# Rotary attention: first-pass tiles dealt to the steps in twos

## The chip, the cores and the metric

One Trainium2 chip, and one NeuronCore of it. The metric is the device time of one execution of the whole program in microseconds (us); the number that counts is the median over runs. Five engines work side by side, each through its own queue in order: TensorE (PE; its weight loads are listed as PEld), VectorE (DVE), ScalarE (ACT), GpSimd (POOL) and SyncE (SP), which issues most transfers. They meet at semaphores. Matmul results go to eight PSUM banks of 512 float32 columns.

## The reference

The input is 4 sequences of 1024 tokens with 128 features. The program computes a block of four residual layers; the change lies in the first of them:

```
x = x + attention_a(layernorm(x))    # rotary, 16 heads of 8 features, causal softmax over 1024 keys
x = x + ffn(layernorm(x))            # quantised weights, silu gate
x = x + attention_b(layernorm(x))    # 16 heads of 64, a learned bias by distance
x = x + ffn(layernorm(x))
```

Attention a, for one head: `att = softmax(mask(q k^T / sqrt(8)))`, `out = att v`, with q and k rotated by position.

## The kernel before

**Units.** The 4 x 16 heads of attention a are worked through in 16 units of four heads each (`UNITS`, `G4`). The queries and keys of a unit's heads 0 and 2 lie in partitions 0 to 63 of a buffer (`stack`), those of heads 1 and 3 in partitions 64 to 127. So a matmul of an even head uses one half of TensorE's rows and one of an odd head the other half.

**First pass.** It finds the largest score of every query row. The causal triangle of one head is cut into nine *tiles* of 512 columns, one PSUM bank each, so a unit has 36 (`TILES`). Two of the nine are made of diagonal blocks: there a matmul with the identity (L792, all rows of the array) first writes the mask into the bank, and four 128-column score matmuls (L794) add to it. Below such a tile is called a *masked* tile. The other seven are plain score matmuls: four blocks of 128 columns, two of 256, or one of 512. VectorE reduces every tile to row maxima (L734). The tiles go round a ring of three banks: tile n may be written once the reduction of tile n-3 is done (L790). After the last one VectorE joins the maxima (L740), GpSimd cuts them into three bfloat16 parts (L636 to L642), TensorE transposes these (L846), ScalarE negates them (L710), and SP copies them into the unit's buffer by two transfers (L579). There they are three further rows of the query, against keys' rows of ones, so that the scores of the second pass come out with the maximum already taken off.

**Second pass.** It runs in 12 *steps* (`SECOND_PASS`): steps 0 to 3 for the first 512 queries, steps 4 to 11 for the others, each with one block of 128 keys. Queries ahead of the keys are left out, so the steps have 512, 384, 256, 128, then 512 five times, then 384, 256 and 128 columns. A step has four score matmuls, one a head (L816), the exponentials of these on ScalarE (L696), the zeroing of the diagonal block on GpSimd (L618; steps 0 to 3 and 8 to 11), and the *product* with the values (L832, four heads side by side), which TensorE issues one step late. Scores go round a second ring of four banks. After the product issued in steps 1 and 5 the sums of the half before are transposed (L840), and after that of step 8 the row maxima (L846).

**Where the two passes meet.** TensorE's order within a step is fixed by hand: a place for first-pass tiles stands behind each of the four score matmuls, and the product (of the step before) ends the step.

```
IN_A_STEP = (0, "place", 1, "place", 2, "place", 3, "place", "product")
```

Places 0 and 2 take tiles of odd heads, places 1 and 3 those of even heads, so that a tile runs in the row half that the score matmul ahead of it doesn't use. `interleave()` says how many tiles stand at each of the 48 places; `first_pass_order()` says which. The tiles of unit u+2 begin at step 7 of unit u (`LATER`) and end at step 6 of unit u+1; what is left in unit 0's own prologue is `EARLY`, the number of tiles that stand ahead of unit 0's first step. The last two units have fewer: unit 14 has tiles in steps 0 to 6 only, unit 15 none. VectorE's queue takes the reductions in the same order.

Of the kernel before, what the change touches and what calls it, by code (L numbers as in the profile page):

```python
# [20 lines left out]
P = 128  # L21
B, T, D = 4, 1024, 128
NT = B * T // P
CH = 512
# [430 lines left out]
SECOND_PASS = [(qc, kt, max(0, kt * P - qc * CH)) for qc in range(T // CH) for kt in range((qc + 1) * TPC)]  # L455
STEPS = len(SECOND_PASS)
DIAG_STEPS = [s for s, (qc, kt, _) in enumerate(SECOND_PASS) if kt >= qc * TPC]
TILES = G4 * len(FIRST_PASS)
# [8 lines left out]
SLOTS_1 = IN_A_STEP.count("place")  # L467
# [3 lines left out]
MAX_T = LATER + 1  # L471


def interleave():

    weight = [CH - off + P for _, _, off in SECOND_PASS for _ in range(SLOTS_1)]
    order = list(range(LATER * SLOTS_1, STEPS * SLOTS_1)) + list(range(LATER * SLOTS_1))
    out, at, seen, taken = [None] * len(weight), 0, [0, 0], [0, 0]  # L480
    for place in order:
        half = 1 - place % 2
        seen[half] += weight[place]
        upto = -(-TILES // 2 * seen[half] // sum(weight[1 - half::2]))
        out[place] = (at, at + upto - taken[half])
        at += upto - taken[half]
        taken[half] = upto
    return order, out


PLACE_ORDER, PLACES = interleave()


# [1416 lines left out]
```

## Time and profile before

| | us |
|---|---|
| runs | 1828.10, 1828.19, 1830.68 |
| median | 1828.19 |
| the profiled execution's own time | 1829.18 |
| its span in the profile | 1827.4 |

The span runs from the first to the last instruction of the program; the 1.8 us around it belong to the profiled execution's own time. That execution stands 1.0 us above the median of the runs. The rotary attention takes some 420 us of the span, from about 104 to 525 us; its units 1 to 13 go by at one period, to a hundredth of a microsecond.

### The profile page before, as it was taken

The page shows a single profiled execution, that of the slowest core. Times are in us where ns is not written, and L with a number is a line of the kernel's source. Part 1 is how long each engine was busy: PE and PEld are TensorE (multiplying, and loading weights), DVE is VectorE, ACT ScalarE, POOL GpSimd, SP SyncE. Part 2 cuts the span into 40 slices and gives each one's busy share as a digit, 9 for nine tenths or more (in the row PEclk, how much of TensorE's full clock was granted, in tenths as well). Part 3 has the DMA queues.
Part 4 walks back from the last instruction along what each step waited for, and adds up shares of the span by engine and source line. Part 5 has one row for each costly group of instructions (what it writes and reads, how often), then busy time and mean ns, then how long its engine had stood idle before and what let it go on. Part 6 is the DMA issues. An engine that isn't in the chain of part 4 may idle for free. (4 is left out here: it accounts for less than half of the span.)

```text
span 1827.4 us, 35195 instructions
## 1 busy us (share of the span) xinstructions
PE 1737.2 (95%) x11897; PEld 941.2 (52%) x11897; DVE 1235.7 (68%) x3009; ACT 1112.9 (61%) x2607; POOL 612.8 (34%) x955
## 2 busy tenths in 40 slices
PE   6799999999988899999999999999999999999888
PEld 3333333333334456666666666666666666666543
DVE  6888888888637666666666666666666666666564
ACT  5448888888863366566566566566566666666422
POOL 6613332333332233333333333333333333333311
PEclk9779999999999999999999999999999999999999
DMA  4501111111101100000000000000000000000011
GB/s 126 159 2 46 42 37 39 46 45 34 31 28 43 43 11 13 24 13 13 24 13 13 24 13 13 24 13 12 25 12 13 24 13 13 24 13 13 20 41 41
DMA packets 57152, 54.62 MB, mean 30 GB/s; under 512 B 7570, under 2 KB 50354, under 8 KB 56982
## 3 DMA queue, kind: packets, MB, share of 16 engines
q1 hardware_dynamic: 56566, 51.18, 9.7%
q8 instruction: 97, 1.59, 0.4%
q10 hardware_dynamic: 416, 1.25, 0.2%
q14 instruction: 73, 0.60, 0.1%
HBM read 36.84 MB, written 11.56 MB: 26 GB/s over the span
## 5 line engine op out<-in xcount | busy, mean ns | idle before, releaser
L1542 POOL TENSOR_SCALAR room<-room,b_rden 128x256 f32<-128x256 f32 (+7 forms) x512 | 374.9, 745 | 721.4 <-DVE b_rden L1630 721.4
L1576 ACT ACTIVATE room<-room,b_neg_max 128x256 f32<-128x256 f32 (+7 forms) x512 | 393.9, 772 | 246.9 <-DVE b_neg_max L1623 246.9
L1623 DVE CUSTOM_DVE_ANT_0 room<-ps,band 128x256 f32<-128x256 f32 (+7 forms) x512 | 359.9, 754 | 151.3 <-PE ps L1731 106.0
L734 DVE TENSOR_REDUCE row_max<-ps 128x1 f32<-128x512 f32 (+2 forms) x576 | 357.5, 683 | 48.0 <-PE ps L794 45.6
L696 ACT ACTIVATE probs<-ps 128x512 f32<-128x512 f32 (+3 forms) x768 | 317.1, 508 | 54.3 <-PE ps L816 46.5
L1740 PE MATMUL ps<-identf,room 128*128 128x128 f32 x2304 | 316.1, 280 | 11.4 <-ACT pair_qk L1566 1.8
L1740 PEld LDWEIGHTS ps<-identf,room 128*128 128x128 f32 x2304 | 252.8, 141 | 108.8 <-issue 56.5
L1731 PE MATMUL ps<-pair_qk 64*128 64x512 f32 (+3 forms) x1536 | 292.6, 506 | 2.8 <-DVE b_neg_max L1623 2.8
L1640 DVE COPY probsT<-ps 128x256 f32<-128x256 f32 (+2 forms) x256 | 137.0, 540 | 106.1 <-PE ps L1740 106.1
L794 PE MATMUL ps<-stack 64*128 64x128 bf16 (+2 forms) x1280 | 179.0, 274 | 8.3 <-issue 6.8
L1731 PEld LDWEIGHTS ps<-pair_qk 64*128 64x128 f32 x1536 | 130.2, 187 | 100.9 <-issue 87.6
L816 PE MATMUL ps<-stack 64*128 64x512 bf16 (+3 forms) x768 | 171.0, 329 | 2.6 <-ACT probs L696 0.6
L832 PE MATMUL ps<-probs,v_unit 128*9 128x512 f32 (+3 forms) x1536 | 159.9, 488 | 4.2 <-POOL probs L618 2.5
L618 POOL TENSOR_SCALAR_AFFINE_SELECT probs<-probs 128x256 f32<-128x256 f32 x256 | 103.9, 406 | 173.6 <-ACT probs L696 167.6
L1709 PE MATMUL ps<-x_normT,w_pair 128*128 128x512 f32 x256 | 140.4, 632 | 0.0
L1640 DVE COPY room<-ps 128x384 f32<-128x384 f32 (+1 forms) x128 | 79.8, 624 | 69.1 <-PE ps L1740 69.1
L1587 ACT COPY probsT<-ps 128x384 f32<-128x384 f32 x192 | 95.1, 495 | 51.0 <-PE ps L1740 47.1
L816 PEld LDWEIGHTS ps<-stack 64*128 64x128 bf16 x768 | 55.5, 94 | 109.3 <-ACT probs L696 85.9
L794 PEld LDWEIGHTS ps<-stack 64*128 64x128 bf16 x1280 | 73.4, 96 | 65.0 <-issue 38.7
L1576 ACT ACTIVATION_READ_ACCUMULATOR room<-room,b_neg_max 128x1 f32 x512 | 97.3, 190 | 0.0
L1566 ACT ACTIVATE pair_qk<-ps 128x512 f32<-128x512 f32 x64 | 37.5, 586 | 94.4 <-PE ps L1709 94.4
L1768 PE MATMUL ps<-probsT,room 128*64 128x256 f32 (+1 forms) x768 | 85.0, 364 | 0.6 <-DVE room L1646 0.6
(181 smaller groups left out, 1932.6 us busy)
## 6 DMA issues: line engine op xcount, KB each, us to landing
band<-bias_rows_dram SPq DMA_DIRECT2D x64, 128.0 KB, 2.1
stack<-qk_parts_dram SPq DMA_DIRECT2D x64, 96.0 KB
qk_parts_dram<-room SPq DMA_DIRECT2D x6, 768.0 KB, 4.7
stack<-qk_parts_dram SPq DMA_DIRECT2D x64, 64.0 KB
bias_rows_dram<-bias_rows_once_dram SPq DMA_DIRECT2D x16, 192.0 KB, 3.7
w_pair<-L_attn_b_Wq SPq DMA_DIRECT2D x33, 64.0 KB, 1.9
w_pair<-L_attn_b_Wk SPq DMA_DIRECT2D x33, 64.0 KB, 2.0
w_pair<-L_attn_b_Wv SPq DMA_DIRECT2D x33, 64.0 KB, 1.9
```

The costliest lines, as they stand in the source:

```text
L696: act.activation(pt[s % 3][:, h, off:CH], ring("scores", u * (G4 * STEPS) + G4 * s + h)[:, off:CH], ACT.Exp, scale=float(HD_A) ** -0.5).th ...
L734: dve.reduce_max(dst, src, AX.X).then_inc(p1_max, 1)
L794: ins = pe.matmul(ps1[n % RING][:, col * P:(col + w) * P], q_side(i, h)[:, qt * P:(qt + 1) * P], k_side(i, h)[:, k0 * P:(k0 + w) * P], sta ...
L816: pe.matmul(ring("scores", n)[:, off:CH], k_side(i, h)[:, kt * P:(kt + 1) * P], q_side(i, h)[:, qc * CH + off:(qc + 1) * CH], start=True, ...
L832: ins = pe.matmul(psO[32 * h:32 * h + VW, off:CH], vu[i][:, kt, h, :], pt[s % 3][:, h, off:CH], start=kt == 0, stop=kt == last)
L1542: pool.tensor_scalar(p, p, rden[:, slot, k, h:h + 1], 1.0, ALU.mult, ALU.mult).then_inc(norm_done, 1)
L1576: act.activation(p, p, ACT.Exp, bias=mneg[:, slot, k, h:h + 1], scale=-1.0, accum_out=den[:, slot, k, h:h + 1]).then_inc(exp_done, 1)
L1623: dve.tensor_tensor_reduce(out=sc[slot][:, h, lo:lo + w], in0=psS[h][:, lo:lo + w], in1=band[par][:, h, T - w:T], scale=1.0, scalar=-LOW, ...
L1640: dve.tensor_copy(dst, src[:, 0:len(blocks) * P].rearrange("p (h n q) -> p h n q", h=h1 - h0 + 1, q=P)).then_inc(dve_out, 1)
L1709: ins = pe.matmul(dst, w3[:, k // 2, :], x, start=True, stop=True)
L1731: ins = pe.matmul(psS[h][:, at + lo:at + hi], qk[par][rows, 0, qt * P:(qt + 1) * P], qk[par][rows, 1, lo:hi], start=True, stop=True)
L1740: ins = pe.transpose(dst[:, n * P:(n + 1) * P], sc[slot][:, h, lo + b * P:lo + (b + 1) * P], g.identf[:, :])
```

## The change

The number of tiles at each place is no longer worked out from weights of the steps' columns. A list gives each step one *two* or two *twos*; a two is one tile of an odd head and one of an even head, and they fill the step's places from the front.

```diff
+TWOS_OF_STEP = [2, 1, 1, 1, 2, 2, 2, 2, 2, 1, 1, 1]
+assert 2 * sum(TWOS_OF_STEP) == TILES
+
 def interleave():
-    weight = [CH - off + P for _, _, off in SECOND_PASS for _ in range(SLOTS_1)]
     order = list(range(LATER * SLOTS_1, STEPS * SLOTS_1)) + list(range(LATER * SLOTS_1))
-    out, at, seen, taken = [None] * len(weight), 0, [0, 0], [0, 0]
+    out, at = [None] * len(order), 0
     for place in order:
-        half = 1 - place % 2
-        seen[half] += weight[place]
-        upto = -(-TILES // 2 * seen[half] // sum(weight[1 - half::2]))
-        out[place] = (at, at + upto - taken[half])
-        at += upto - taken[half]
-        taken[half] = upto
+        step, slot = divmod(place, SLOTS_1)
+        upto = at + (slot < 2 * TWOS_OF_STEP[step])
+        out[place] = (at, upto)
+        at = upto
     return order, out
```

The order of the 36 tiles among themselves stays as it was. The number in each step becomes:

| step | 7 | 8 | 9 | 10 | 11 | 0 | 1 | 2 | 3 | 4 | 5 | 6 |
|---|---|---|---|---|---|---|---|---|---|---|---|---|
| columns of a score | 512 | 512 | 384 | 256 | 128 | 512 | 384 | 256 | 128 | 512 | 512 | 512 |
| tiles before | 4 | 4 | 4 | 2 | 2 | 2 | 4 | 2 | 2 | 4 | 4 | 2 |
| tiles now | 4 | 4 | 2 | 2 | 2 | 4 | 2 | 2 | 2 | 4 | 4 | 4 |

`EARLY` goes from 16 to 14. What TensorE's queue holds at three places of every unit follows. `stack` is a unit's queries and keys, `probs` the exponentials, `v_unit` the values, `identb` the identity; 9x512 x4 is a product. Line numbers of the changed kernel are one higher.

**TensorE at step 6, from the transposes of the sums to the product that ends the step.** Before:

```order
L840 MATMUL ps<-identf,oT 128x128 x4
L816 MATMUL ps<-stack 128x512
L794 MATMUL ps<-stack 128x512
L816 MATMUL ps<-stack 128x512
L794 MATMUL ps<-stack 128x512
L816 MATMUL ps<-stack 128x512 x2
L832 MATMUL ps<-probs,v_unit 9x512 x4
```

and now:

```order
L841 MATMUL ps<-identf,oT 128x128 x4
L817 MATMUL ps<-stack 128x512
L793 MATMUL ps<-mask_query_key,identb 128x512
L795 MATMUL ps<-stack 128x128 x4
L817 MATMUL ps<-stack 128x512
L795 MATMUL ps<-stack 128x512
L817 MATMUL ps<-stack 128x512
L795 MATMUL ps<-stack 128x512
L817 MATMUL ps<-stack 128x512
L795 MATMUL ps<-stack 128x512
L833 MATMUL ps<-probs,v_unit 9x512 x4
```

Step 6 now holds four tiles, the first of them masked; before it held two plain ones.

**TensorE at steps 9 and 10.** Step 9 before, up to its product:

```order
L816 MATMUL ps<-stack 128x384
L794 MATMUL ps<-stack 128x256 x2
L816 MATMUL ps<-stack 128x384
L794 MATMUL ps<-stack 128x256 x2
L816 MATMUL ps<-stack 128x384
L794 MATMUL ps<-stack 128x256 x2
L816 MATMUL ps<-stack 128x384
L792 MATMUL ps<-mask_query_key,identb 128x512
L794 MATMUL ps<-stack 128x128 x4
L832 MATMUL ps<-probs,v_unit 9x512 x4
```

and now step 9 with the scores and tiles of step 10:

```order
L817 MATMUL ps<-stack 128x384
L795 MATMUL ps<-stack 128x256 x2
L817 MATMUL ps<-stack 128x384
L795 MATMUL ps<-stack 128x256 x2
L817 MATMUL ps<-stack 128x384 x2
L833 MATMUL ps<-probs,v_unit 9x512 x4
L817 MATMUL ps<-stack 128x256
L795 MATMUL ps<-stack 128x256 x2
L817 MATMUL ps<-stack 128x256
L793 MATMUL ps<-mask_query_key,identb 128x512
L795 MATMUL ps<-stack 128x128 x4
L817 MATMUL ps<-stack 128x256 x2
```

The last two tiles of step 9, one of them masked, have moved behind its product, into step 10.

**TensorE at step 0.** Before:

```order
L816 MATMUL ps<-stack 128x512
L794 MATMUL ps<-stack 128x512
L816 MATMUL ps<-stack 128x512
L794 MATMUL ps<-stack 128x512
L816 MATMUL ps<-stack 128x512 x2
L832 MATMUL ps<-probs,v_unit 9x128 x4
```

and now:

```order
L817 MATMUL ps<-stack 128x512
L793 MATMUL ps<-mask_query_key,identb 128x512
L795 MATMUL ps<-stack 128x128 x4
L817 MATMUL ps<-stack 128x512
L795 MATMUL ps<-stack 128x256 x2
L817 MATMUL ps<-stack 128x512
L795 MATMUL ps<-stack 128x512
L817 MATMUL ps<-stack 128x512
L795 MATMUL ps<-stack 128x512
L833 MATMUL ps<-probs,v_unit 9x128 x4
```

A masked tile and a tile of two 256-column blocks now stand in step 0 ahead of the two that were there. Step 1 gives up its last two.

## Rows read from the trace of the kernel before

**Rows 1.** One unit: busy of PE, PEld, DVE, ACT, POOL; granted clock; DMA.

```profile
270.00:296.00 26.00, 25.59 (x243) 9.24 (x241) 22.97 (x40) 21.73 (x55) 8.16 (x22) 1.00 0.14 42
```

**Rows 2.** VectorE in order of time, steps 2 to 11 and the next join: start, us.

```profile
274.45 1.29 DVE L734 TENSOR_REDUCE row_max<-ps 128x1 f32<-128x512 f32 x2 [0.63 <-PE ps L794]
276.40 6.07 DVE L734 TENSOR_REDUCE row_max<-ps 128x4 f32<-128x512 f32 x10 [0.50 <-PE ps L794]
283.07 1.29 DVE L734 TENSOR_REDUCE row_max<-ps 128x1 f32<-128x512 f32 x2 [0.60 <-PE ps L794]
284.40 0.38 DVE L740 TENSOR_REDUCE row_max_joined<-row_max 128x32 f32<-128x128 f32 x1
284.90 0.69 DVE L734 TENSOR_REDUCE row_max<-ps 128x4 f32<-128x512 f32 x1
285.67 4.26 DVE L734 TENSOR_REDUCE row_max<-ps 128x4 f32<-128x512 f32 x7
290.17 2.48 DVE L734 TENSOR_REDUCE row_max<-ps 128x2 f32<-128x512 f32 x4 [0.24 <-PE ps L794]
294.82 1.29 DVE L734 TENSOR_REDUCE row_max<-ps 128x4 f32<-128x512 f32 x2 [0.45 <-PE ps L794]
...
310.39 0.38 DVE L740 TENSOR_REDUCE row_max_joined<-row_max 128x32 f32<-128x128 f32 x1
```

**Rows 3.** TensorE in order of time, steps 1 to 5 of the same unit.

```profile
271.17 0.39 PE L792 MATMUL ps<-mask_query_key,identb 128*128 128x512 bf16 x1
271.50 0.46 PE L794 MATMUL ps<-stack 64*128 64x128 bf16 x5
271.73 0.49 PE L816 MATMUL ps<-stack 64*128 64x384 bf16 x2
...
272.45 1.05 PE L832 MATMUL ps<-probs,v_unit 128*9 128x512 f32 x8
...
274.02 0.28 PE L816 MATMUL ps<-stack 64*128 64x256 bf16 x1
...
275.43 0.28 PE L816 MATMUL ps<-stack 64*128 64x128 bf16 x3
...
281.05 1.05 PE L832 MATMUL ps<-probs,v_unit 128*9 128x512 f32 x8
```

**Rows 4.** TensorE, step 6 and the first score of step 7.

```profile
282.62 0.39 PE L816 MATMUL ps<-stack 64*128 64x512 bf16 x1
...
283.37 1.05 PE L832 MATMUL ps<-probs,v_unit 128*9 128x512 f32 x8
284.35 0.39 PE L816 MATMUL ps<-stack 64*128 64x512 bf16 x1
```

**Rows 5.** TensorE, step 9 to the next unit's first score.

```profile
289.74 0.33 PE L816 MATMUL ps<-stack 64*128 64x384 bf16 x1
...
290.92 0.39 PE L792 MATMUL ps<-mask_query_key,identb 128*128 128x512 bf16 x1 [0.24 <-DVE row_max L734]
...
291.57 1.05 PE L832 MATMUL ps<-probs,v_unit 128*9 128x512 f32 x8
292.55 0.39 PE L816 MATMUL ps<-stack 64*128 64x256 bf16 x3
...
294.07 0.39 PE L792 MATMUL ps<-mask_query_key,identb 128*128 128x512 bf16 x1
...
294.78 0.62 PE L832 MATMUL ps<-probs,v_unit 128*9 128x256 f32 x8
295.33 0.39 PE L816 MATMUL ps<-stack 64*128 64x512 bf16 x1
```

**Rows 6.** ScalarE in order of time, steps 6 to 8 of unit 14.

```profile
490.99 5.99 ACT L696 ACTIVATE probs<-ps 128x512 f32<-128x512 f32 x12
```

**Rows 7.** VectorE ahead of unit 0 and in its first steps.

```profile
105.20 11.27 DVE L734 TENSOR_REDUCE row_max<-ps 128x4 f32<-128x512 f32 x18 [0.32 <-PE ps L794]
```

**Rows 8.** SP's issues between steps 9 and 0: the two transfers of row maxima.

```profile
290.14 1.58 SPq L579 DMA_DIRECT2D stack<-max_rows  x2
```

## The prediction

> **What bounds the kernel now.** I first looked at one unit of the rotary attention, 26 us from join to join: 310.39 less 284.40 is 25.99 [rows 2]. In it TensorE is listed as busy for 25.59, VectorE for 22.97, ScalarE for 21.73, at a granted clock of 1.00 [rows 1], which is the 2.4 GHz level; 512 columns stream in 0.21 us there. So nothing but TensorE seems full. The order of time on VectorE says otherwise. Its reductions come in trains (ten in 6.07 us from 276.40, seven in 4.26 from 285.67), and ahead of a train it waits 0.24 to 0.63 us for a matmul [rows 2]. TensorE in turn waits for VectorE: at 290.92 the mask matmul follows a reduction that began at 290.17 and takes 0.69 [rows 2, 5]. So the two engines bound the unit by turns, through the ring of three banks. Where VectorE has a train, it sets the pace. Where TensorE has gone through a product and the transposes (1.57 us from 272.45 to the next score at 274.02 [rows 3]), VectorE has run dry, and the next tile restarts it. The busy sums say nothing of that; only the order within the steps does.
>
> The Trainium skill ("Perfetto Trace Analysis", section "Identifying the Most-Contended Engine") says that matmul occupancy is no good measure of TensorE, and that the engine with the highest occupancy should be improved first. By that VectorE would be the one to look at, and as its work stays the same, the sum would be no change at all. The waits in the rows above agree with its first half; I weigh the second as a rival below.
>
> **What the change costs, step by step.** No instruction of the units is added or removed. What counts is when TensorE reaches its products. I need a few prices.
> - A reduction takes 0.69 us and the next of a train follows 0.60 later ((6.07 - 0.69) / 9) [rows 2].
> - The matmul that needs its bank starts 0.06 after its end (290.17 + 0.69 to 290.92) [rows 2, 5].
> - A masked tile costs TensorE 0.33 for the mask (271.17 to 271.50) and 0.23 for its blocks (to the score at 271.73 in the same row half) [rows 3]. Its reduction starts 0.75 after the mask does (294.07 to 294.82) [rows 2, 5].
> - Turning between row halves and the whole array costs 0.10: step 6 has three 0.21 streams one behind the other (two scores beside tiles, then two scores together) in 0.75, from 282.62 to 283.37 [rows 4].
> - From a product to the next score: 0.98 at 512 columns (283.37 to 284.35 [rows 4]), 0.55 at 256 (294.78 to 295.33 [rows 5]); so 0.77 at 384 and 0.34 at 128.
>
> From these follows the price of a full step that begins with a masked tile while VectorE is dry. Score 0.21, turn 0.10, then 0.75: the reduction starts 1.06 after the step. It ends at 1.75, the fourth tile starts at 1.81, and with 0.21 and 0.10 the product at 2.12. The fourth tile waits for the first, and the product is queued behind the fourth tile.
>
> *Steps 9 to 11.* Before, from step 9's score to the next unit's, 289.74 to 295.33: 5.59 [rows 5]. Now step 9 holds two tiles: 0.21 + 0.21 + 0.16 + 0.10 = 0.68 to its product, against 1.83 before (to 291.57). Then 0.98. Step 10 takes the masked tile in: 0.21 + 0.11 + 0.10 + 0.33 + 0.23 + 0.11 + 0.10 = 1.19. Then 0.77. Step 11 has two small plain tiles: 0.41 by TensorE alone, 0.57 if its product waits for the zeroing of step 10, whose last two scores now stand behind the mask. I take 0.57 as the nearer. Then 0.55. Sum 4.74: a gain of 0.85. With 0.41 it is 1.01; if step 10's mask had to wait 0.2, it is 0.65.
>
> *Steps 0 and 1.* Before, from the unit's first score (295.33 less 25.99, 269.34) to the product at 272.45: 3.11 [rows 2, 3, 5]. Now step 0 begins with the masked tile. Its reduction starts at 1.06, the third of that train ends at 1.06 + 1.20 + 0.69 = 2.95, and step 1's mask, three tiles later in the ring, starts at 3.01. With 0.33 + 0.23 + 0.16 + 0.10 the product comes at 3.83: a loss of 0.72. Step 1's lost pair is already in that. The least would be some 0.3, if step 1 did not wait for the ring; I see no more than 0.9.
>
> *Steps 2 to 5.* Step 2 keeps its shape: 1.41 to step 3's score (274.02 to 275.43 [rows 3]). Step 3 has plain tiles ahead of its scores instead of a masked one: 0.43 by TensorE alone, 0.93 before; I take 0.73, held by GpSimd's zeroing of step 2, which the change does not make earlier. Then 0.55. The masked tile is now the first of step 4, on a dry VectorE. Step 5's fourth tile waits for the fifth reduction of the train: 1.06 + 4 x 0.60 + 0.69 + 0.06 = 4.21 after step 4's score, and the product follows at 4.52. Sum 7.21, against 7.03 (274.02 to 281.05): a loss of 0.18, between -0.1 and +0.4.
>
> *Steps 6 to 8.* This is the largest term. Step 5's product and the transposes take 1.57, so VectorE is dry at step 6, where it already waited 0.60 [rows 2]. The step went from score to product in 0.75 [rows 4]; with a masked tile first and three more it is 2.12. Then the chain of VectorE: its four reductions end at 1.06 + 3 x 0.60 + 0.69 = 3.55. Step 7's first reduction cannot come before the join. Before, it came 0.54 after the last one's end (283.07 + 1.29 = 284.36 to 284.90 [rows 2]); I take the same: 4.09 after step 6's score, where it was 284.90 - 282.62 = 2.28. That is 1.81 late. In steps 7 and 8 VectorE runs one train, 1 + 7 reductions to 289.93 [rows 2], and TensorE keeps to it, so nothing is caught up before step 9. Loss 1.81, with bounds 1.4 (half of the step's lateness regained) and 2.1.
>
> Per unit -0.85 + 0.72 + 0.18 + 1.81 = **+1.86 us**, a period near 27.85. This holds 14 times (units 0 to 13): 26.0. Unit 14 has step 6's pair too, but no tiles behind; ScalarE runs its steps 6 to 8 without a wait, twelve exponentials in 5.99 us [rows 6], and hides some 0.2 of 0.18 + 1.37: +1.4 (0 if unit 15 gave it back, 1.55 at most). Ahead of unit 0 two tiles fewer are reduced, in a stretch where VectorE never stops [rows 7]; they come back within unit 0, so at most 2 x 0.60 is gained and at least nothing: -0.8. Sum 26.0 + 1.4 - 0.8 = 26.6. From the profiled execution's 1829.18 that is 1855.8; the median of the runs stands 1.0 lower, so **1854.8**.
>
> Other queues: SP's transfers of the row maxima are issued from 290.14 to 291.72 [rows 8], 3.6 us ahead of the score that needs them; 0.85 less leaves 2.8, so I cost them at nothing, with up to 0.3 a unit if they land later than that. The loads of the next unit's buffer start at the unit's end and get more time. ScalarE and GpSimd keep their work; the stages behind the attention only start later.
>
> **The rivals.**
> 1. *The swap cancels.* Full and half-full steps trade places, two each way: step 9 falls from 1.83 to 0.68, step 6 should then rise from 0.75 to about 1.8, and so with steps 0 and 1. Sum 0: 1828. The same time comes if the busiest engine alone decides, which has the same work as before. (It is the rule of the Trainium skill's page named above, carried on to the time.) For it: VectorE's work is unchanged and it has 3 us to spare. Against it: the spare time lies where TensorE is late, and step 6 is followed by the join.
> 2. *Faster: ScalarE covers the new tiles.* In steps 0 and 6 four exponentials of 512 columns need about 2.0 us (5.99 / 12 each [rows 6]), longer than TensorE's 0.75. If step 0's and 6's tiles fit under that, the 0.85 of steps 9 to 11 stays, and step 1's lost pair gives some 0.5 more: -1.35 x 14 = -19, 1809. It decides where the fourth tile starts less than about 1.2 after the step's score, and the product so by 1.5. Against it: 1.81 by the ring.
> 3. *A smaller loss.* Part of step 6's 1.81 is regained in steps 7 and 8, where the scores would be ready early: +0.6 to +1.1 a unit, 1837 to 1844.
> 4. *A larger loss.* The row maxima land late, and step 10 waits for the ring: +2.4 to +2.7 a unit, 1863 to 1867.
>
> **How the numbers follow.** The bounds of the terms leave +1.2 to +2.4 a unit, and with the ends 1845 to 1863 for the main case: 0.66. Rival 3 has 0.11, rival 4 0.10, rival 1 0.07, rival 2 0.06. The range 1839 to 1867 leaves out rivals 1 and 2 and about a third of rival 3, 0.17. What this kernel's measurement can tell from no change is 0.2%, 3.7 us: faster 0.06, same 0.07, slower 0.87.
>
> **What would show it.** Joins 27.85 us apart instead of 25.99. In step 6 one masked tile, a wait of VectorE over 1 us ahead of it, and its product about 2.1 us behind the first score. Step 9 at 0.7 and its four exponentials earlier than before relative to the step; step 0 near 2.1. If joins stand 26.0 apart, the ring does not hold the products as I think; if step 6 is as reckoned but the period is not, steps 7 to 11 have slack that I did not see.

## The result: 1858.4 us, 1.6% slower

The changed kernel took 1858.37 us (median of four runs, 1857.85 to 1859.73); the kernel before took 1829.43 beside it. The ratio is 1.016, 95% interval 1.0147 to 1.0173. The forecast was 1854.8, slower, with 1839 to 1867 as its range. The profiled execution took 1857.85 with a span of 1856.1, 28.7 us more than the span of before.

One unit after the change, from join to join; the columns are those of [rows 1]:

```profile
297.44:325.27 27.83, 26.97 (x242) 9.39 (x241) 23.05 (x39) 22.12 (x55) 8.01 (x22) 1.00 0.14 38
```

The period went from 25.99 to 27.83 (forecast 27.85). VectorE is busy about as long as before (23.05, before 22.97 [rows 1]); so it now stands still for 4.78 us of a unit instead of 3.0. Where it does is seen in its order of time, which answers to [rows 2] (steps 7 to 6, then the next join):

```profile
297.44 0.38 DVE L741 TENSOR_REDUCE row_max_joined<-row_max 128x32 f32<-128x128 f32 x1
297.86 0.69 DVE L735 TENSOR_REDUCE row_max<-ps 128x4 f32<-128x512 f32 x1
...
298.63 4.23 DVE L735 TENSOR_REDUCE row_max<-ps 128x4 f32<-128x512 f32 x7
303.12 1.29 DVE L735 TENSOR_REDUCE row_max<-ps 128x2 f32<-128x512 f32 x2 [0.27 <-PE ps L795]
304.80 1.45 DVE L735 TENSOR_REDUCE row_max<-ps 128x2 f32<-128x512 f32 x2 [0.39 <-PE ps L795]
306.75 1.29 DVE L735 TENSOR_REDUCE row_max<-ps 128x2 f32<-128x512 f32 x2 [0.51 <-PE ps L795]
308.57 3.68 DVE L735 TENSOR_REDUCE row_max<-ps 128x4 f32<-128x512 f32 x6 [0.53 <-PE ps L795]
313.31 2.10 DVE L735 TENSOR_REDUCE row_max<-ps 128x1 f32<-128x512 f32 x3 [1.06 <-PE ps L795]
...
316.66 4.87 DVE L735 TENSOR_REDUCE row_max<-ps 128x4 f32<-128x512 f32 x8 [0.54 <-PE ps L795]
322.75 2.48 DVE L735 TENSOR_REDUCE row_max<-ps 128x4 f32<-128x512 f32 x4 [1.22 <-PE ps L795]
325.27 0.38 DVE L741 TENSOR_REDUCE row_max_joined<-row_max 128x32 f32<-128x128 f32 x1
```

The wait ahead of step 6 (322.75) is 1.22 us where it was 0.60, the one ahead of step 2 (313.31) 1.06 where it was 0.63. The join follows the fourth reduction of step 6 at once.

TensorE of the changed kernel in step 6 and up to step 7's score, against [rows 4]:

```profile
293.86 0.39 PE L817 MATMUL ps<-stack 64*128 64x512 bf16 x1
294.18 0.39 PE L793 MATMUL ps<-mask_query_key,identb 128*128 128x512 bf16 x1
294.50 0.46 PE L795 MATMUL ps<-stack 64*128 64x128 bf16 x5
...
295.68 0.39 PE L795 MATMUL ps<-stack 64*128 64x512 bf16 x1
295.99 1.04 PE L833 MATMUL ps<-probs,v_unit 128*9 128x512 f32 x8
296.97 0.39 PE L817 MATMUL ps<-stack 64*128 64x512 bf16 x1
```

The score is at 293.86, the fourth tile at 295.68, the product at 295.99: 1.82 and 2.13 after it. By the rows before, the product came at 0.75. And steps 9 to 11, against [rows 5]:

```profile
302.69 0.33 PE L817 MATMUL ps<-stack 64*128 64x384 bf16 x1
...
303.39 1.04 PE L833 MATMUL ps<-probs,v_unit 128*9 128x512 f32 x8
304.37 0.28 PE L817 MATMUL ps<-stack 64*128 64x256 bf16 x1
...
305.56 0.83 PE L833 MATMUL ps<-probs,v_unit 128*9 128x384 f32 x8
306.32 0.23 PE L817 MATMUL ps<-stack 64*128 64x128 bf16 x1
...
306.94 0.62 PE L833 MATMUL ps<-probs,v_unit 128*9 128x256 f32 x8
307.50 0.39 PE L817 MATMUL ps<-stack 64*128 64x512 bf16 x1
```

Step 9 reaches its product in 0.70 (before 1.83), step 10 in 1.19, step 11 in 0.62; from 302.69 to 307.50 it is 4.81, before 5.59.

### The profile page after: what moved, and what is told of

Its sections match the earlier page's. It is cut to its first block and busy times, and to the rows that moved or that the text cites. A ratio compares the mean times of both kernels' runs of the same rounds, so it can differ in the third digit from the quotient of the medians.

```text
span 1856.1 us, 35195 instructions
## 1 busy us (share of the span) xinstructions
PE 1758.4 (95%) x11897; PEld 943.8 (51%) x11897; DVE 1236.6 (67%) x3009; ACT 1118.9 (60%) x2607; POOL 610.8 (33%) x955
## 5 line engine op out<-in xcount | busy, mean ns | idle before, releaser
L697 ACT ACTIVATE probs<-ps 128x512 f32<-128x512 f32 (+3 forms) x768 | 324.8, 504 | 70.2 <-PE ps L817 67.2
L795 PE MATMUL ps<-stack 64*128 64x128 bf16 (+2 forms) x1280 | 184.6, 274 | 15.5 <-issue 6.8
L817 PE MATMUL ps<-stack 64*128 64x512 bf16 (+3 forms) x768 | 182.9, 329 | 1.7 <-ACT probs L697 0.6
L795 PEld LDWEIGHTS ps<-stack 64*128 64x128 bf16 x1280 | 70.5, 97 | 91.8 <-DVE row_max L735 52.9
L817 PEld LDWEIGHTS ps<-stack 64*128 64x128 bf16 x768 | 62.2, 94 | 106.8 <-ACT probs L697 81.6
```

The costliest lines, as they stand in the source:

```text
L697: act.activation(pt[s % 3][:, h, off:CH], ring("scores", u * (G4 * STEPS) + G4 * s + h)[:, off:CH], ACT.Exp, scale=float(HD_A) ** -0.5).th ...
L795: ins = pe.matmul(ps1[n % RING][:, col * P:(col + w) * P], q_side(i, h)[:, qt * P:(qt + 1) * P], k_side(i, h)[:, k0 * P:(k0 + w) * P], sta ...
L817: pe.matmul(ring("scores", n)[:, off:CH], k_side(i, h)[:, kt * P:(kt + 1) * P], q_side(i, h)[:, qc * CH + off:(qc + 1) * CH], start=True, ...
```

## The experiments

The theory that stood after the result: in a full step the product is queued behind the fourth tile, that one waits through the ring of three for the reduction of the first, and this is longest where a masked tile leads a step on a dry VectorE. The rival: the counts make the loss, each pair moved from a narrower to a wide step costing alike, in whatever order the tiles stand. Steps are given below by the time from their first score to the product that ends them. All kernels compute the whole reference. Edits are against the changed kernel where nothing else is said.

**One swap at a time.** In the first, step 6 has step 9's pair and steps 0 and 1 are as before:

```diff
-TWOS_OF_STEP = [2, 1, 1, 1, 2, 2, 2, 2, 2, 1, 1, 1]
+TWOS_OF_STEP = [1, 2, 1, 1, 2, 2, 2, 2, 2, 1, 1, 1]
```

> The list of twos is [1, 2, 1, 1, 2, 2, 2, 2, 2, 1, 1, 1]: the pair of step 9 goes to step 6 as in the changed kernel, steps 0 and 1 keep one and two twos as before. Ring theory (a step's product waits behind its fourth tile, that one for the reduction of the first, and VectorE passes step 6's lateness on through the join): by the walk of the prediction steps 0 and 1 take 3.67 us to the product instead of 3.83, all else as in the changed kernel, so a period near 27.65 and a median near 1856. Rival (each pair moved from a narrower step to a wide one costs the same): half of the loss, a period near 26.9, 1843.

Measured: 1857.97 us, ratio 1.0154 (1.014 to 1.0168), period 27.83. Steps 0 and 1 take 3.82 to the product, not 3.67, which is the changed kernel's 3.83. They have the counts of before, but as step 9 takes two tiles fewer, every tile behind it moves on by two, and a masked one leads step 0 here too. In the second, step 0 has step 1's pair:

```diff
-TWOS_OF_STEP = [2, 1, 1, 1, 2, 2, 2, 2, 2, 1, 1, 1]
+TWOS_OF_STEP = [2, 1, 1, 1, 2, 2, 1, 2, 2, 2, 1, 1]
```

> The list of twos is [2, 1, 1, 1, 2, 2, 1, 2, 2, 2, 1, 1]: only the pair of step 1 goes to step 0, steps 6 and 9 as before. Ring theory: in step 0 four plain-first tiles meet a VectorE that still has a train; the step's product comes 1.3 us later and step 1 gives all of it back (3.1 us to its product, 3.11 before): a period within 0.15 of 25.99, a median of 1826 to 1831. Rival (each moved pair costs the same): a period near 26.9, 1843.

Measured: 1833.91 us, ratio 1.0026 (1.0017 to 1.0035), period 26.15: 0.16 over the kernel before, a hair past the edge that I gave, and the time 2.9 past it. Step 0 takes 2.02 (before 0.77) and step 1 gives nearly all of it back, with 0.87 (before 2.00). So the rival falls: one swap costs all of it, the other next to nothing.

**The places alone.** The counts of before, each pair at the first places of its step:

```diff
-TWOS_OF_STEP = [2, 1, 1, 1, 2, 2, 2, 2, 2, 1, 1, 1]
+TWOS_OF_STEP = [1, 2, 1, 1, 2, 2, 1, 2, 2, 2, 1, 1]
```

> The counts of before, [1, 2, 1, 1, 2, 2, 1, 2, 2, 2, 1, 1], but every pair at the first places of its step; this differs from the kernel before in steps 3, 10 and 11 alone, whose pair stood at the last two places. Ring theory: the masked tile of steps 3 and 11 is reduced 0.07 us sooner, and the zeroing of the step comes later by as much: a period of 25.9 to 26.1, a median of 1826 to 1830. Rival (the places, not the counts, make the loss, since scores 3 and 4 and their exponentials come later in steps that are zeroed): a period over 26.5, 1836 or more.

Measured: 1830.86 us, ratio 1.0005 (0.9996 to 1.0014), period 26.04; the median lies 0.9 us past the upper end given. The ratio's interval contains 1: the places make no difference that shows.

**A plain tile at the head of step 6.** Two of its tiles exchanged, nothing else:

```diff
 ORDER_1 = first_pass_order()
+ORDER_1[32], ORDER_1[34] = ORDER_1[34], ORDER_1[32]
```

> The changed kernel with two of step 6's tiles exchanged: a plain tile comes first, the masked one third. Same counts, same work. Ring theory: the first reduction starts 0.43 us after the step's score instead of 1.07, so the fourth tile starts at about 1.2 instead of 1.8 and the product at 1.6 instead of 2.14; the join and step 7's first reduction come 0.58 sooner: a period near 27.25, a median near 1850. Rival (the step's four tiles cost their time on TensorE, the mask 0.33 and a turn wherever they stand): no change, 27.8 and 1858.

Measured: 1848.34 us, ratio 1.0104 (1.0089 to 1.012), period 27.21 (27.25 expected). VectorE of this kernel at step 6, the join and step 7:

```profile
318.13 2.49 DVE L736 TENSOR_REDUCE row_max<-ps 128x1 f32<-128x512 f32 x4 [0.60 <-PE ps L796]
320.65 0.37 DVE L742 TENSOR_REDUCE row_max_joined<-row_max 128x32 f32<-128x128 f32 x1
321.06 0.69 DVE L736 TENSOR_REDUCE row_max<-ps 128x4 f32<-128x512 f32 x1
```

The wait is 0.60 where it was 1.22, with four tiles in the step as in the changed kernel; the product comes after 1.61. The masked tile at the head of the step cost 0.6 us a unit.

**The product out of the queue.** If the product is late because it stands behind the fourth tile, put it ahead, in the changed kernel and in the kernel before:

```diff
-IN_A_STEP = (0, "place", 1, "place", 2, "place", 3, "place", "product")
+IN_A_STEP = (0, "place", 1, "place", 2, "place", 3, "product", "place")
```

> The changed kernel with the order within a step changed: the product stands ahead of the fourth place for tiles instead of behind it. Same work. Queue theory (the product is late because it is queued behind the fourth tile, which waits for the ring): products of steps 0, 4, 5 and 6 come 0.4 to 0.8 us sooner after the step's score, and the period falls by at least 0.5 to 27.3 or less, median 1851 or less. Rival (VectorE's train and the join alone pass the lateness on; the product's place is of no account): the fourth tile, now without a score beside it, comes later still, and the period stays within 0.2 of 27.82 or grows, 1855 or more.

> The kernel before with the product ahead of the fourth place. Queue theory: the full steps 1, 4, 5, 7, 8 and 9, which take 1.6 to 2.1 us to their product, release it 0.3 to 0.6 sooner; where VectorE then has a train nothing is gained, so about a third of that remains: a period of 24.8 to 25.6, median 1808 to 1822. Rival (VectorE's train sets the pace): 26.0 or more, 1828 or more.

Measured: 1860.72 us, ratio 1.0171 (1.0157 to 1.0185), period 28.08; and from the kernel before 1853.29, ratio 1.0129 (1.0114 to 1.0145), period 27.64. Both expectations of my theory failed. TensorE in step 6 of the first, with VectorE's train below:

```profile
324.21 0.39 PE L817 MATMUL ps<-stack 64*128 64x512 bf16 x1
...
325.82 1.04 PE L833 MATMUL ps<-probs,v_unit 128*9 128x512 f32 x8
326.80 0.40 PE L795 MATMUL ps<-stack 64*128 64x512 bf16 x5
```

```profile
323.73 0.69 DVE L735 TENSOR_REDUCE row_max<-ps 128x1 f32<-128x512 f32 x1 [0.20 <-PE ps L795]
325.28 2.63 DVE L735 TENSOR_REDUCE row_max<-ps 128x4 f32<-128x512 f32 x4 [0.86 <-PE ps L795]
327.95 0.38 DVE L741 TENSOR_REDUCE row_max_joined<-row_max 128x32 f32<-128x128 f32 x1
```

The product does come 0.5 sooner, 1.61 after the score. But the fourth tile then starts only behind it (326.80), without a score beside it, and the next step begins 0.2 later after its product. From score to score steps 0, 4, 6 and 7 of this kernel are 0.24 to 0.30 shorter than in the changed kernel, but steps 1 and 5 are 0.30 and 0.23 longer and step 8 is 0.85 longer, so more is lost than gained. A sooner product is thus no gain where it puts off the tile behind it. Whether a late product would be a loss by itself these two kernels don't show, since they move the tile as well.

**A fourth bank for the tiles.** One PSUM bank moved from the ring of scores to the ring of tiles, in the changed kernel and in the kernel before:

```diff
-RING = 3
-RING_2 = 4
+RING = 4
+RING_2 = 3
...
-        psS = [bank(7), bank(0), bank(1), bank(2)]
-        ps1 = [bank(RING + n) for n in range(RING)]
+        psS = [bank(7), bank(0), bank(1)]
+        ps1 = [bank(2 + n) for n in range(RING)]
```

> The changed kernel with one PSUM bank moved from the ring of scores (4 to 3) to the ring of tiles (3 to 4). Ring theory: a step's fourth tile no longer waits for the reduction of its first, so steps 4 and 6 reach their product after about 1.6 us instead of 2.14; what it takes back is that the fourth score now waits for the exponential of the first, some 1.1 after the step's score, which lengthens the steps of two tiles from about 0.7 to about 1.3 where ScalarE has no work left over. The first gives about 2 us a unit, the second takes 0.5 to 2.5: a period of 26.3 to 28.3. What decides is the length of steps 4 and 6 to their product: 1.6 to 1.7 by the ring theory, 2.1 if the ring isn't what holds them.

> The kernel before with one PSUM bank moved from the ring of scores to the ring of tiles. Ring theory: steps 1, 4, 5, 7, 8 and 9 come to their products 0.1 to 0.4 sooner, since VectorE's pace still holds most of them; steps of two tiles lose as much by the ring of scores: a period of 25.4 to 27. If the ring is not what holds the full steps, only the loss remains: over 26.5.

Measured: 1863.92 us, ratio 1.0191 (1.0177 to 1.0205), period 27.98; and 1862.05, ratio 1.018 (1.0166 to 1.0194), period 27.95. In the first, steps 4 and 6 fall to 1.61, as the ring theory wants: the ring is what holds them. Steps 1, 2, 5 and 9 lose it again (2.10 for 1.35, 0.96 for 0.65, 2.27 for 2.05, 1.18 for 0.70), behind the ring of scores. In the second the full steps hardly move (step 4 2.04, step 8 1.62, step 9 1.83; before 2.08, 1.62 and 1.82) while steps 0 and 6 go from 0.76 to 1.39, and my expectation for it, up to 27, was wrong. Whether the ring of tiles held the full steps of the old counts stays open: in step 4 of this kernel the fourth score now waits for an exponential (at 289.94, 1.08 after the step's first score), so one wait may only have taken the place of another.

**The order of the tiles, counts kept.** From the exchange in step 6 and from the two failures I formed the theory anew: the period is VectorE's fixed work, some 23 us, plus the time in which it is dry, and a masked tile at the head of a step that meets a dry VectorE lengthens that by 0.6. First the changed kernel with the masked tile third in steps 0, 4 and 6:

```diff
 ORDER_1 = first_pass_order()
+for a, b in ((14, 16), (24, 26), (32, 34)):
+    ORDER_1[a], ORDER_1[b] = ORDER_1[b], ORDER_1[a]
```

> The changed kernel, its counts kept, with the masked tile of steps 0, 4 and 6 moved from first to third place of its step (three pairs of tiles exchanged). Dry theory (what the period consists of is VectorE's fixed work plus the time in which it is dry, and a masked tile at the head of a step lengthens that by 0.6 us): step 0 reaches its product after 1.6 us and steps 0 and 1 together lose 0.46 less, step 4 starts step 5's train 0.5 sooner, step 6 gives 0.6 as in the run where it alone was exchanged. A period of 26.1 to 26.6, median 1833 to 1841. Rival (the counts make the loss; the gain of step 6's exchange is all there is): a period near 27.2, 1848.

Measured: 1833.24 us, ratio 1.0019 (1.001 to 1.0028), period 26.02, slightly under the lower end given. VectorE in steps 2 to 6:

```profile
301.75 2.11 DVE L737 TENSOR_REDUCE row_max<-ps 128x1 f32<-128x512 f32 x3 [1.10 <-PE ps L797]
...
303.93 5.43 DVE L737 TENSOR_REDUCE row_max<-ps 128x1 f32<-128x512 f32 x9
309.97 2.49 DVE L737 TENSOR_REDUCE row_max<-ps 128x1 f32<-128x512 f32 x4 [0.61 <-PE ps L797]
```

The wait ahead of step 4 is gone (0.54 at 316.66 above), that of step 6 is half as long, and a unit takes as long as before the change, with the changed counts. So the counts alone don't make the loss; with them it hangs on which tile leads a full step. Of the 4 us that remain in the time most lies outside the steady units: unit 0 is 2.9 us longer than in the kernel before, join to join, and the part behind the last join 1.9 longer, while the first join comes 1.0 sooner.

Then the counts of before at the first places, no masked tile leading a step that meets a dry VectorE. And the same with steps 9 to 11 alone so ordered (of the list below, entries 10 to 15 only):

```diff
-TWOS_OF_STEP = [2, 1, 1, 1, 2, 2, 2, 2, 2, 1, 1, 1]
+TWOS_OF_STEP = [1, 2, 1, 1, 2, 2, 1, 2, 2, 2, 1, 1]
...
 ORDER_1 = first_pass_order()
+ORDER_1 = [ORDER_1[n] for n in [0, 1, 2, 3, 4, 5, 6, 7, 8, 9, 14, 13, 10, 15, 12, 11, 16, 17, 18, 19, 20, 21, 22, 23, 30, 25, 26, 29, 28, 27, 24, 31, 32, 33, 34, 35]]
```

> The counts of before at the first places of each step, with the tiles in another order: no masked tile is the first of a step that meets a dry VectorE. Step 3 begins plain, step 4's masked tile goes from fourth to second place, step 5 takes step 3's, step 9's goes from fourth to third place and step 11's from first to second. Dry theory: step 9 reaches its product after 1.5 us instead of 1.83, steps 3 to 5 give 0.2: a period of 25.4 to 25.8, median 1820 to 1826, faster than both kernels. Rival (with the old counts the trains of VectorE already set the pace): 25.9 to 26.1, 1828 to 1831.

> The same with steps 9 to 11 alone in the new order, steps 3 to 5 as before. Dry theory: step 9 at 1.5 us instead of 1.83, step 11 up to 0.14 longer: a period of 25.6 to 25.9, median 1823 to 1828. Rival: 26.0, 1829 to 1831.

Measured: 1825.58 us, ratio 0.9981 (0.9972 to 0.999), period 25.64; and with steps 9 to 11 alone 1828.38, ratio 0.9996 (0.9987 to 1.0005), period 25.87. Both periods are as expected; the second does not show in the time, which lies between what was expected and the rival's. VectorE in the first, from step 9 to the next join:

```profile
288.93 5.18 DVE L736 TENSOR_REDUCE row_max<-ps 128x2 f32<-128x512 f32 x8 [0.24 <-PE ps L796]
...
299.03 2.11 DVE L736 TENSOR_REDUCE row_max<-ps 128x1 f32<-128x512 f32 x3 [0.64 <-PE ps L796]
...
301.21 5.67 DVE L736 TENSOR_REDUCE row_max<-ps 128x1 f32<-128x512 f32 x9
307.48 1.29 DVE L736 TENSOR_REDUCE row_max<-ps 128x1 f32<-128x512 f32 x2 [0.60 <-PE ps L796]
308.80 0.37 DVE L742 TENSOR_REDUCE row_max_joined<-row_max 128x32 f32<-128x128 f32 x1
```

Steps 9 to 11 are one train of eight where [rows 2] has three with waits of 0.24, 0.43 and 0.45 between them (the middle one is not among the rows), and step 3's wait of 0.50 is gone: its tiles follow those of step 2 without a gap (301.21). This is the only kernel of the study that is faster than the kernel before, by 0.19%.

## Why the forecast held, point by point

- **Steps 9 to 11.** Forecast 4.74, measured 4.81. Step 9 was forecast at 0.68 and took 0.70, step 10 at 1.19 and took 1.19, step 11 at 0.57 and took 0.62.
- **Steps 0 and 1.** Forecast 3.83 to the product; measured 2.14 + 0.34 + 1.35 = 3.83.
- **Steps 2 to 5.** Step 3 was reckoned at 0.73, held by the zeroing on GpSimd; it took 0.74, and its product shows that wait:

```profile
286.48 0.23 PE L817 MATMUL ps<-stack 64*128 64x128 bf16 x1
...
287.21 0.62 PE L833 MATMUL ps<-probs,v_unit 128*9 128x256 f32 x8 [0.24 <-POOL probs L619]
```

- **Steps 6 to 8.** Product forecast at 2.12, measured 2.13; step 7's first reduction forecast at 4.09, measured 297.86 - 293.86 = 4.00, since that reduction here follows the join's end (297.82) at once; before, its tile came 0.12 after the join's end (284.78 to 284.90), and I carried that over. From step 2's score to step 9's it is 17.63 (285.06 to 302.69), before 15.72: +1.91, forecast +1.99.
- **The period** so came out at 27.83 for 27.85, and units 1 to 13 together at 24.1 us for 24.2. One of them (unit 12) took 0.29 more than the others, in step 3, whose product waited 0.53 for GpSimd's zeroing instead of 0.24; why the zeroing came later there is not known.
- **The steps that failed: ahead of unit 0, and unit 14.** The sum has the loss of steps 0 and 1 fourteen times, in units 0 to 13. Unit 14 has the new tiles in these steps too and lost 0.71 there; its term of 1.4 leaves that out, and 2.05 was measured. The other failure is the -0.8 ahead of unit 0: it gave nothing. These are unit 0's first tile and first score, first before the change and then after it:

```profile
77.69 0.58 PE L794 MATMUL ps<-stack 64*128 64x128 bf16 x4 [6.78 <-issue]
...
113.20 0.63 PE L816 MATMUL ps<-stack 64*128 64x512 bf16 x1
```

```profile
76.93 0.58 PE L795 MATMUL ps<-stack 64*128 64x128 bf16 x4 [6.78 <-issue]
...
111.10 0.63 PE L817 MATMUL ps<-stack 64*128 64x512 bf16 x1
```

  From the first tile the score now comes 1.34 us sooner (34.17 for 35.51), where I had allowed 1.2 at most. But from there to step 2's score unit 0 takes 7.03 us for 4.97, which is 2.06 more; the walk has 0.72, and units 1 to 14 lost 0.71. So all of the 1.34 is given back. TensorE is then still at the lower of its clock levels. TensorE of the changed kernel at step 1's product:

```profile
116.45 1.75 PE L833 MATMUL ps<-probs,v_unit 128*9 128x512 f32 x8
118.13 0.28 PE L817 MATMUL ps<-stack 64*128 64x256 bf16 x1
```

  and its stretch from 112 to 118 us, with the granted clock in the seventh column:

```profile
112.00:118.00 6.00, 6.00 (x30) 1.64 (x29) 4.34 (x7) 3.60 (x8) 1.63 (x4) 0.51 0.01 3
```

  The same two of the kernel before:

```profile
117.19 1.05 PE L832 MATMUL ps<-probs,v_unit 128*9 128x512 f32 x8
118.17 0.28 PE L816 MATMUL ps<-stack 64*128 64x256 bf16 x1
```

```profile
112.00:118.00 6.00, 5.87 (x34) 1.88 (x33) 5.65 (x11) 3.92 (x8) 1.22 (x3) 0.59 0.01 3
```

  That product took 1.68 us to the next score instead of 0.98, which is 0.70 of what was given back. I had priced a stretch at 1.2 GHz with rows at 2.4. By the clock of the profile step 2's score stands at nearly the same time in both (118.13 and 118.17), but that is chance: the changed kernel's first tile starts 0.76 sooner, nothing of the change stands ahead of it, and over all profiled executions of this study it starts between 76.4 and 77.8.
- **What was not forecast: 1.4 us behind the attention.** The first matmuls of the feed-forward layer ran slowly in the changed kernel's profile, as its TensorE rows and then the clock of that stretch show:

```profile
555.55 1.92 PE L1272 MATMUL ps<-room,w_gateT 128*128 128x512 f32 x2
557.26 1.52 PE L1276 MATMUL ps<-room,w_upT 128*128 128x512 f32 x2
```

```profile
535.00:560.00 25.00, 21.71 (x151) 8.05 (x149) 4.33 (x17) 19.19 (x45) 9.00 (x17) 0.93 0.03 12
```

  In the kernel before the same two pairs took 1.02 each, at 1.00. This does not go with the counts. The kernel with the counts of before at the first places has it too:

```profile
529.93 1.77 PE L1272 MATMUL ps<-room,w_gateT 128*128 128x512 f32 x2
531.49 1.92 PE L1276 MATMUL ps<-room,w_upT 128*128 128x512 f32 x2
```

  and the changed kernel with step 6's two tiles exchanged does not (1.02 and 1.02). From the last product of the attention to the end it is 1300.7 to 1301.1 us in four of the thirteen profiles, that of the kernel before among them, and 1302.0 to 1302.7 in the other nine.

The difference of the two spans adds up from these: forecast 26.6; from the first tile to unit 1's first score 1.95 instead of 1.06 (1.86 less 0.8), so 0.9 more; units 1 to 13 0.1 less; unit 14 0.65 more; then the earlier first tile, 0.8 less, and the slow stretch behind the attention, 1.4 more: 28.7. The last two are no part of the change, and it is luck how much of them falls into one pair of profiles.

Of the rivals, *the swap cancels* falls with the time itself and with the two kernels that made one swap each, and *ScalarE covers the new tiles* with step 6's fourth tile at 1.82, where it had to be under 1.2. *A smaller loss* falls because steps 7 and 8 regained nothing (step 7's first reduction was 1.72 late, step 9's score 1.71), and *a larger loss* because step 10 took its 1.19 without a wait for the ring. The Trainium skill's rule on the most-contended engine ("Perfetto Trace Analysis", section "Identifying the Most-Contended Engine"), carried on to the time, would have left it alone. Its reading of TensorE's busy time agrees with the trace: TensorE was listed as busy for 25.59 of 26.00 us [rows 1], and yet the fastest kernel above does a unit's work in 25.64. As a forecast the rule does not agree, since with the same counts and the same work on every engine the exchange of three pairs of tiles moved the period from 27.83 to 26.02. The same page of the Trainium skill (section "Optimization Strategy") takes a gap that repeats as a possible sign of too few buffers. Step 6's gap was of that kind, and a fourth bank did shorten the step to 1.61, but the bank had to come from the scores, and the time rose.

In one point my picture was off though the unit's numbers were not: I named the late product as the loss. The kernels with the product ahead of the fourth tile show that it can come 0.5 sooner without any gain, as the tile behind it then comes later. What the periods follow is how long VectorE is dry, and the walk got this right because it followed both engines. That dry time is an account of the period and not by itself a cause; the exchanges of tiles are what shows a cause, for steps 0, 4 and 6 together and for step 6 alone.

## What to carry to other kernels

Where two engines share a small ring, look for the moments at which the consumer has run dry, and give the producer its quickest item there; keep items with a long lead for the middle of a train. Equal counts and equal busy sums say little: exchanging three pairs of tiles gave back 25 of the 29 us that the new counts had cost. Price work at the start of a program with rows from that stretch, since the clock may differ: here it was 0.50 against 1.00 later. And count from a mark that the change can't move, such as the first tile here, before two profiles are laid side by side.

## What I had not expected of the hardware

- TensorE ran at the 1.2 GHz level until about 117 us, over the whole of unit 0's first pass and the tiles of unit 1 that stand ahead of unit 0's first score, though it is listed as busy for 6.51 of 7 us (105 to 112 us of the kernel before, granted 0.50). The 1.34 us that two tiles fewer gained there came back within unit 0's steps 0 and 1.
- A short fall to the lower level came behind the attention in nine of the thirteen profiled executions, with the counts of before and with the new ones, and not in the other four, after the same waits of TensorE (0.57 and 0.80 us ahead of its last product and transposes, in the kernel before and in the changed one alike). From the last product to the end the nine took 0.9 to 2.1 us more than the four. What decides it stays open.
